# Softmax weights transposed by DMA instead of TensorE, attend in fp16 parts, sums divided out on the output

**Trace summary.** How to read it: one execution, slowest core, us unless ns; L and a number is a source line. 1 busy time by engine, 2 the same in 40 slices (tenths; PEclk the granted TensorE clock), 3 DMA queues, 4 the chain that set the end, 5 groups by cost and what they waited for, 6 DMA issues and landing times.

```text
span 491.2 us, 9375 instructions
## 1 busy us (share of the span) xinstructions
PE 429.0 (87%) x2767; PEld 295.9 (60%) x2767; DVE 413.1 (84%) x836; ACT 302.1 (62%) x582; POOL 243.4 (50%) x281
## 2 busy tenths in 40 slices
PE   3899999999999999999999999886535999999996
PEld 2677666566566566566566566554224677777775
DVE  2977798899899899899899899888788777777885
ACT  3867657657657656756766766756123866666671
POOL 3124353553553553553553553555354467776673
PEclk9999999999999999999999999999655999999999
DMA  8100230130130130130130130400000000000001
GB/s 241 48 23 21 76 85 23 55 85 23 53 85 21 53 85 21 53 85 21 53 85 21 53 85 21 123 19 1 0 1 0 0 0 0 0 0 1 1 0 44
DMA packets 38929, 20.55 MB, mean 42 GB/s; under 512 B 10368, under 2 KB 37504, under 8 KB 38912
## 3 DMA queue, kind: packets, MB, share of 16 engines
q1 hardware_dynamic: 38480, 18.75, 13.3%
q10 hardware_dynamic: 432, 1.57, 0.9%
HBM read 8.26 MB, written 0.52 MB: 18 GB/s over the span
## 4 chain that ended last, share of the span: by engine, by line
PE 46%; DVE 24%; issue 10%; ACT 8%; POOL 8%; DMA 2%; DVEq 0%; POOLq 0%; SPq 0%; ACTq 0%
DVE p_lo L1157 14%; PE ps L716 13%; PE ps L718 10%; PE ps L717 10%; POOL p_hi L386 8%; PE ps L809 4%; ACT prob L551 3%; PE ps L945 3%; ACT probT L559 3%; PE ps L810 3%; DMA tok<-in_ctx 2%; DVE xh L1073 2%; DVE sc L1142 1%; DVE p_rinv L1152 1%; DVE p_scaled L1149 1%
## 5 line engine op out<-in xcount | busy, mean ns | idle before, releaser
L386 POOL TENSOR_TENSOR p_hi<-prob,p_rinv 128x512 f16<-128x512 f32 x128 | 142.1, 1130 | 153.8 <-DVE p_rinv L1152 153.8
L1157 DVE SCALAR_TENSOR_TENSOR p_lo<-prob,p_rinv,p_hi 128x512 f16<-128x512 f32 x128 | 145.6, 1138 | 15.8 <-POOL p_hi L386 15.8
L551 ACT ACTIVATE prob<-sc,neg_max 128x512 f32<-128x512 f32 x128 | 92.2, 720 | 46.9 <-DVE neg_max L1142 45.1
L559 ACT ACTIVATE probT<-ps 128x512 f32<-128x512 f32 x128 | 75.3, 589 | 45.2 <-PE ps L810 45.2
L809 PE MATMUL ps<-ident,p_hi 128*128 128x128 f16 x512 | 72.6, 222 | 24.7 <-DVE p_lo L1157 24.5
L1142 DVE CUSTOM_DVE_ANT_0 sc<-ps,mask_add 128x512 f32<-128x512 f32 x128 | 87.1, 685 | 6.4 <-PE ps L718 2.1
L809 PEld LDWEIGHTS ps<-ident,p_hi 128*128 128x128 f16 x512 | 47.0, 98 | 69.3 <-DVE p_lo L1157 68.2
L810 PE MATMUL ps<-ident,p_lo 128*128 128x128 f16 x512 | 71.3, 220 | 0.0
L821 PE MATMUL ps<-probT,v_st 128*64 128x256 f32 x512 | 64.0, 393 | 1.8 <-ACT probT L559 1.8
L716 PE MATMUL ps<-kv_hi,q_hi 128*128 128x512 f32 x128 | 59.6, 466 | 0.0
L1340 DVE TENSOR_TENSOR h<-h,ps 128x1024 f32<-128x1024 f32 (+1 forms) x32 | 39.1, 1221 | 20.0 <-PE ps L945 19.1
(11 more groups left out here) (184 smaller groups left out, 781.2 us busy)
## 6 DMA issues: line engine op xcount, KB each, us to landing
v_st<-v_all SPq DMA_DIRECT2D x32, 256.0 KB, 2.7
m_st<-w_all SPq DMA_DIRECT2D x8, 256.0 KB, 2.4
wup_s<-in_L_ffn_W_up SPq DMA_DIRECT2D x8, 256.0 KB, 3.3
wdn_s<-in_L_ffn_W_down SPq DMA_DIRECT2D x8, 256.0 KB, 3.7
wkv_s<-in_L_xattn_Wkv ACTq DMA_DIRECT2D x2, 512.0 KB, 7.3
wo_st<-w_all SPq DMA_DIRECT2D x8, 128.0 KB, 2.0
x_in<-in_x SPq DMA_DIRECT2D x2, 256.0 KB, 8.3
wq_s<-in_L_xattn_Wq ACTq DMA_DIRECT2D x1, 512.0 KB, 8.1
```

Of the source, the lines that this page charges most:

```text
L386: pool.tensor_tensor(p_hi[:, t, :], prob[:, t, :], p_rinv[:, t:t + 1].broadcast_to([P, KEYS]), ALU.mult).then_inc(s_phi, 1)
L551: act.activation(prob[:, t, :], sc[:, t % 2, :], ACT.Exp, bias=neg_max[:, t:t + 1], scale=-1.0, accum_out=p_sum[:, t:t + 1]).then_inc(s_ex ...
L559: act.activation(probT[:, head, :, qt * P:(qt + 1) * P], ps[:, T_BANK + t % 2, :].rearrange("p (k c) -> p k c", k=KT), ACT.Copy).then_inc( ...
L1157: dve.scalar_tensor_tensor(out=p_lo[:, t, :], in0=prob[:, t, :], scalar=p_rinv[:, t:t + 1], in1=p_hi[:, t, :], op0=ALU.mult, op1=ALU.subtr ...
```

**Old kernel.**

| what | before |
|---|---|
| median of 3 runs | 492.75 us (492.19 to 492.75) |
| span of the profiled execution | 491.2 us |
| TensorE (PE) busy | 429.0 us (87%) |
| VectorE (DVE) busy | 413.1 us (84%) |
| ScalarE (ACT) busy | 302.1 us (62%) |
| GpSimd (POOL) busy | 243.4 us (50%) |
| low part of the weights, VectorE, 128 tiles | 145.6 us, 1138 ns each |
| chain that ended last | PE 46%, DVE 24%, ACT 8%, POOL 8% |

**Computes.**

```python
q = (ln @ Wq) * 64 ** -0.5                  # 4 x 256 x 1024
k, v = split(concat([xn, ln], 1) @ Wkv)     # 4 x 512 x 1024 each
attn = softmax(where(mask, q @ k.T, max_neg))       # by head, 256 x 512
out = layer_norm((attn @ v) @ Wout)
x = x + out
# experts: top 8 of 64 by x @ centroids.T, sigmoid weights
x = x + silu(x @ Ws_up) @ Ws_down + sum_e w_e * silu(x @ W_up[e]) @ W_down[e]
```

**Modification.** The weights stay unnormalised: ScalarE's exponential is shifted by ln 4096, and the high part (a copy, two tiles on ScalarE and two on GpSimd) and the low part (GpSimd) are fp16 in one tile of 128 x 1024. Four transposing DMAs a step, issued by SyncE, turn these tiles. Attend multiplies fp16 high and low parts of values and weights, 24 matmuls. The inverse sums are spread over the partitions by four matmuls with the identity, copied by ScalarE, and multiplied on the attention output by VectorE; project is one fp32 matmul. Values are split in fp16 parts in the opening, scaled by a range that is computed there. Attend of a step comes two steps after its scores; staging copies of values and weights are gone; the loop is written out on every engine. The selector of the experts is filled by ScalarE instead of GpSimd.

```diff
-            ("sc", [P, 2, KEYS], F32), ("prob", [P, TILES, KEYS], F32),
-            ("p_hi", [P, TILES, KEYS], F16), ("p_lo", [P, TILES, KEYS], F16),
-            ("probT", [P, 2, KT, S], F32), ("ao_hi", [P, S], F32R), ("ao_lo", [P, S], F32R),
+        (sc, prob, p16, pT, rinv_sb, ao), end2 = lay(step_base, [
+            ("sc", [P, TILES, KEYS], F32), ("prob", [P, TILES, KEYS], F32),
+            ("p16", [P, TILES, 2, KEYS], F16),
+            ("pT", [P, 2, 2, 2 * KT, QT, P], F16), ("rinv_sb", [P, S], F32), ("ao", [P, S], F32),
...
-        between = {1: ["t2"], 2: ["m1"], 3: ["t3", "m2"], 5: ["m3"], 7: ["q0"], 8: ["q1"], 9: ["q2"], 10: ["q3"], 13: ["s0"], 14: ["s1", "x0"], 16: ["x1"],
-                   17: ["s2", "i0"], 18: ["s3", "x2"], 20: ["x3"], 21: ["lo0"], 22: ["i2"], 23: ["lo1"],
-                   26: ["lo2"]}
+        between = {1: ["t2"], 2: ["m1"], 3: ["t3", "m2"], 5: ["m3"], 7: ["q0"], 8: ["q1"], 9: ["q2"], 10: ["q3"], 13: ["s0"], 14: ["s1"],
+                   16: ["s2", "b0"], 17: ["x0", "x1"], 18: ["s3", "b2"], 19: ["h0"], 20: ["x2"], 21: ["h1"], 23: ["x3"]}
         OPENING = [item for n in range(CHUNKS) for item in [f"v{n}"] + between.get(n, [])]
-        OPENING = [(item.rstrip("0123456789"), int(item.lstrip("vtmqsxilo"))) for item in OPENING]
+        OPENING = [(item.rstrip("0123456789"), int(item.lstrip("vtmqsxbh"))) for item in OPENING]
...
+            def turn_p(i, t):
+
+                sp.wait_ge(s_plo, i * TILES + t + 1)
+                if t == 0 and i >= 2:
+                    sp.wait_ge(s_av, i - 1)
+                sp.dma_start_transpose(pT[:, i % 2, t // QT, :, t % QT, :],
+                                       p16[:, t, :, :].rearrange("p a k -> p (a k)")).then_inc(s_turned[t], 16)
+
+            for i in range(STEPS):
+                for t in range(TILES):
+                    turn_p(i, t)
+                if i % B == 2:
+                    if i == 2:
+                        sp.wait_ge(s_maskadd, 1)
+                        sp.wait_ge(s_vlo, CHUNKS)
+                    load_experts(i // B)
...
+            def split_high(i, t):
+
+                pool.wait_ge(s_exp, i * TILES + t + 1)
+                if i:
+                    pool.wait_ge(s_turned[t], 16 * i)
+                pool.tensor_copy(p16[:, t, 0, :], prob[:, t, :]).then_inc(s_phi_pool, 1)
+
+            def split_low(i, t):
+
+                if t < 2:
+                    pool.wait_ge(s_phi_act, i * 2 + t + 1)
+                else:
+                    pool.wait_ge(s_phi_pool, i * 2 + t - 1)
+                pool.tensor_tensor(p16[:, t, 1, :], prob[:, t, :], p16[:, t, 0, :], ALU.subtract).then_inc(s_plo, 1)
+
+            for i in range(STEPS):
+                split_low(i, 0)
+                split_low(i, 1)
+                split_high(i, 2)
+                split_high(i, 3)
+                split_low(i, 2)
+                split_low(i, 3)
...
-            pool.memset(sel16[:, :, :], 0.0).then_inc(s_sel, 1)
...
-                pool.affine_select(out=sel16[:, :, :], in_=sel16[:, :, :], compare_op=ALU.not_equal,
-                                   fill=1.0 / RANGE16, base=-part * E, pattern=[[-1, E], [0, FF]],
-                                   channel_multiplier=1).then_inc(s_sel, 1)
...
+            def exp(i, t):
+                act.wait_ge(s_bias, i * 2 + t // 2 + 1)
+                if i:
+                    act.wait_ge(s_plo, (i - 1) * TILES + t + 1)
+                if i >= 2 and t == 0:
+                    act.wait_ge(s_rinv, i - 1)
+                act.activation(prob[:, t, :], sc[:, t, :], ACT.Exp, bias=p_bias[:, t:t + 1],
+                               scale=-1.0, accum_out=p_sum[:, i % 2, t:t + 1]).then_inc(s_exp, 1)
+
+            def split_high(i, t):
+
+                act.wait_ge(s_exp, i * TILES + t + 1)
+                if i:
+                    act.wait_ge(s_turned[t], 16 * i)
+                act.activation(p16[:, t, 0, :], prob[:, t, :], ACT.Copy).then_inc(s_phi_act, 1)
+
+            def take_inverse(i):
+
+                act.wait_ge(s_rb, i + 1)
+                if i:
+                    act.wait_ge(s_ao, i)
+                act.activation(rinv_sb[:, :], ps[:, Q_BANK, 0:S], ACT.Copy, scale=range_v[:, 7:8]).then_inc(s_rbsb, 1)
...
+                    act.activation(v16[:, n // 2, 0, n % 2 * 512:(n % 2 + 1) * 512], ps[:, v_bank(n), :], ACT.Copy,
+                                   scale=range_v[:, 6:7]).then_inc(s_vhi, 1)
...
+            for i in range(1, STEPS):
+                exp(i, 0)
+                exp(i, 1)
+                split_high(i, 0)
+                if i >= 2:
+                    take_inverse(i - 2)
+                exp(i, 2)
+                split_high(i, 1)
+                exp(i, 3)
+                if i <= STEPS - B:
+                    q_high(i + 3, (i - 1) % B)
...
+            def fill_selector(half):
+
+                cut = slice(half * E // 2, (half + 1) * E // 2)
+                act.activation(sel16[:, cut, :], pick16[:, cut].unsqueeze(2).broadcast_to([P, E // 2, FF]),
+                               ACT.Copy).then_inc(s_sel, 1)
...
-            def transpose_p(k, t):
-
-                pe.wait_ge(s_plo, k + 1)
-                if t >= 2:
-                    pe.wait_ge(s_pTsb, k - 1)
-                for j in range(KT):
-                    cut = slice(j * P, (j + 1) * P)
-                    o = ps[:, T_BANK + t % 2, cut]
-                    pe.matmul(o, p_hi[:, t, cut], ident16[:, :], start=True, stop=False)
-                    mm = pe.matmul(o, p_lo[:, t, cut], ident16[:, :], start=False, stop=True)
-                mm.then_inc(s_pT, 1)
...
+            def attend(i):
+
+                pair, b = i // B, i % B
+                for t in range(TILES):
+                    pe.wait_ge(s_turned[t], 16 * (i + 1))
+                if i:
+                    pe.wait_ge(s_ao, i)
+                terms = [(j, v, p) for v, p in ((0, 0), (0, 1), (1, 0)) for j in range(KT)]
+                for n, (j, v, p) in enumerate(terms):
                     for head in range(2):
                         cut = slice(head * DH, (head + 1) * DH)
-                        mm = pe.matmul(ps[cut, AV_BANK, 0:S], v_st[:, b, j, cut], probT[:, head, j, :],
-                                       start=(j == 0), stop=(j == KT - 1), skip_group_check=True)
+                        mm = pe.matmul(ps[cut, AV_BANK, 0:S],
+                                       v16[:, b * KT + j, v, pair * P + head * DH:pair * P + (head + 1) * DH],
+                                       pT[:, i % 2, head, p * KT + j, :, :].rearrange("p q c -> p (q c)"),
+                                       start=(n == 0), stop=(n == len(terms) - 1), skip_group_check=True)
                 mm.then_inc(s_av, 1)
...
+            def spread_inverse(i):
+
+                pe.wait_ge(s_rinv, i + 1)
+                pe.wait_ge(s_qlo, min(i + 5, STEPS))
+                if i:
+                    pe.wait_ge(s_rbsb, i)
+                for qt in range(QT):
+                    for head in range(2):
+                        t = head * QT + qt
+                        mm = pe.matmul(ps[head * DH:(head + 1) * DH, Q_BANK, qt * P:(qt + 1) * P],
+                                       p_rinv[:, i % 2, t:t + 1].broadcast_to([P, DH]), ident[:, :],
+                                       start=True, stop=True)
+                mm.then_inc(s_rb, 1)
+
+            def project(i):
+
+                pe.wait_ge(s_ao, i + 1)
+                pair, at = i // B, i % B * S
+                pe.matmul(ps[:, OUT_BANK + at // 512, at % 512:at % 512 + S], wo_s[:, pair, :], ao[:, :],
+                          start=False, stop=False, skip_group_check=True).then_inc(s_wout, 1)
...
+            for i in range(1, STEPS + 2):
+                if i < STEPS:
+                    score_step(i, 0)
+                    score_step(i, 1)
+                if i >= 2:
+                    spread_inverse(i - 2)
+                if i >= 3:
+                    project(i - 3)
+                if i < STEPS:
+                    score_step(i, 2)
+                    score_step(i, 3)
+                if i >= 2:
+                    attend(i - 2)
+                if i <= STEPS - B:
+                    pe.wait_ge(s_qlo, i + 3)
+                    if i >= 2:
+                        pe.wait_ge(s_rbsb, i - 1)
+                    queries((i + 3) // B, (i - 1) % B)
...
-            def split_low(k, t):
-
-                dve.wait_ge(s_phi, k + 1)
-                dve.scalar_tensor_tensor(out=p_lo[:, t, :], in0=prob[:, t, :], scalar=p_rinv[:, t:t + 1],
-                                         in1=p_hi[:, t, :], op0=ALU.mult, op1=ALU.subtract)\
-                   .then_inc(s_plo, 1)
...
+            def shift_range(i, t):
+
+                dve.wait_ge(s_masked, i * TILES + t + 2)
+                if i:
+                    dve.wait_ge(s_exp, (i - 1) * TILES + t + 2)
+                dve.tensor_scalar(p_bias[:, t:t + 2], neg_max[:, t:t + 2], LN_RANGE16, None, ALU.add)\
```

(226 more changed lines are left out.)

154 lines of the change are left out of this document (60 added, 94 removed).

**Estimate beforehand.** TensorE and VectorE were taken to bound the loop together; after the change TensorE, about 7 us, in a 7.5 us step. Sum: 492.75 - 53 (loop) - 6 (selector) + 10 (opening, end) = about 444 us, range 408 to 495.

**Effect.** New time over old: 0.9677, so faster.

The changed kernel takes 476.62 us (475.22 to 477.97, 4 runs) against 492.62 us; the ratio is 0.9677, 95% interval 0.9658 to 0.9697. It is 16 us faster. The forecast was 444 us in a range of 408 to 495.

A forecast was written before the change was run, and what follows sets the result against it.

The forecast's parts named there:

- the rival: Attention loop, theory B of the experiments: the transposing DMAs set the step; with half-sized transposes, kernel toward 415 us.
- the gain of the loop: Attention loop: step falls from about 9.2 to 7.5 us, 31 steps save 1.7 us each, 53 us.
- The estimates of the engines' work: Attention loop, per step: TensorE about 7 us, VectorE below 5, GpSimd about 6, ScalarE near 6.
- The doubt named: Attention loop: four 256 KB transposes a step on one DMA queue might be too slow; one plain copy landed after 2.7 us.
- break-even of 2.3 us a transpose: Attention loop: the 9.2 us step divided by its four transposes.
- the way to the slower side: Attention loop: transposes pass singly at 2.7 us, step 10.8 us, kernel about 540 us; chance of slower 0.14.
- The wait for a landed transpose: Attention loop: a tile is written again only when its transpose has landed, which adds waits; no separate size given.
- the opening: Before the loop: splitting the values in fp16 and computing their range costs about 5 us.
- The selector's move from GpSimd to ScalarE: Outside the loop: VectorE's expert input no longer shares its time with GpSimd's selector fill, gaining 6 us.
- The drain: End of the loop: the longer lag costs about 5 us.

**Why the prediction was right in direction and wrong in size.**

The outcome, 16 us faster where 49 were forecast, has one main cause: the attention loop is set by a chain of waits that closes on itself, and not by the busiest engine. A step went from 9.25 us to 8.65 us, though TensorE's work in it fell to about 6.5 us and VectorE's to 3.7 (27.79 and 15.78 us in a 37 us window). The first exponential of a step waited 3.84 us for a small VectorE instruction, its bias, which stood behind the mask of tile 2 and so behind the scores, the projection, the spread of the inverse sums and the copy of the queries out of PSUM. With the bias instructions left out, the kernel took 435.6 us and a step about 7.2 us. That the transposing DMAs set the step was the rival: with half of each tile turned the kernel took 475.1 us against 476.6, and the step stayed at 8.65 us.

- The prediction took TensorE's work, about 7 us, added about 0.5 us of waits for landed transposes, and so put the step at 7.5 us and the gain of the loop at 53 us: this is the step that failed. Its mechanism, that the busiest engine sets the pace, did not hold. TensorE's work was 6.5 us, the waits came to about 2.1 us of an 8.65 us step, and they were not waits for transposes; from the first to the last mask the kernel gained 21.4 us. What the sum lacked is the order of instructions on each engine: the diff puts the new bias behind mask 2, and the spread of inverse sums behind the queries. With the bias only moved ahead of mask 2 the kernel took 463.8 us, and the bias then lasted 1.14 us instead of 0.17, ending with GpSimd's subtraction. Leaving it out gave 28.2 us more. Both parts are needed: where it stood, and what holds it.
- The estimates of the engines' work were near: TensorE 7 us forecast, 6.5 measured; VectorE below 5, measured 3.7; GpSimd about 6, measured 5.8; ScalarE near 6, measured 5.0. GpSimd's number is partly luck: six instructions at the 1.13 us that was assumed give 6.8 us, and the sum is lower because a cast took 0.61 us where a low part took 1.16. Attend as 24 fp16 matmuls took 1.50 us, the spread 0.66.
- The doubt named was the DMA, with a break-even of 2.3 us a transpose. A transpose of 256 KB took 1.4 to 1.65 us of the queue's time (all its traffic on the mean, and the difference to the run with half of each tile turned), below it, and 3.2 us to land. So the way to the slower side did not open. The Trainium skill, page "Advanced Engine Details and Errata", section "X-Bar Transpose (TRN2)", has transposing DMAs as fast as regular ones. This case differs: the transposes moved 159 GB/s of queue time (16.77 MB in 105.4 us; the whole queue 185, 40.78 MB in 220.5 us), the plain traffic of the kernel before 287 GB/s (18.75 MB in 65.3 us), and the measurement decides. The packets of the transposes had 256 bytes, those of the plain traffic 487 on the mean, and no run tells the transposing from the packet size.
- The wait for a landed transpose before its tile is written again, named as a part of the waiting, is nearly absent: in the trace GpSimd's casts wait 1.1 us for it in all.
- Outside the loop: the opening cost 6.2 us (5 forecast). The selector's move from GpSimd to ScalarE gave about 9 us of the 12.0 us behind the loop (6 forecast); with it undone the kernel took 485.8 us. The drain cost 9.2 us (5 forecast); in the trace, attend waits 7.0 us for transposes, nearly all of it there, and the last product with the inverse sums starts at 343.5 us though its attend ended at 336.9, as VectorE's program has the layer norm of the first half ahead of it. No run tested the drain.

VectorE held by GpSimd has a rule in the Trainium skill, page "SBUF — State Buffer", section "SBUF: two separate sides": a GpSimd instruction and a VectorE instruction that runs in a two-port mode, or has two inputs in SBUF while GpSimd reads SBUF too, need one shared pair of ports; whichever starts first keeps it for the whole instruction, and the other blocks until it is free. The traces here agree: the bias took 1.14 us instead of 0.17, with the end at the end of GpSimd's subtraction, and with the selector filled on GpSimd again four VectorE instructions of 1.11 us in all took 8.5 us. In which mode they ran no trace shows.

**What to carry to other kernels.**

When a change takes work off the two busiest engines, follow one step around before dividing busy time by steps: from an instruction of step i to the same instruction of step i + 1, through each wait and each engine's program order. The sum of that loop, not the largest busy time, is the floor; a tiny instruction placed late in an in-order queue, or a PSUM bank shared by two uses, can be what closes it. A small VectorE instruction of the kind that was held here, a tensor_scalar from SBUF to SBUF, should not stand on such a loop beside a busy GpSimd. And when a new order makes a kernel slower, compare the granted clock of the same stretch before the order is blamed: with the queries' low part and the product moved behind masks 0 and 1 of the next step, the kernel took 516.9 us, and by the estimate from its trace nearly all of the loss was TensorE's lower clock.

**What the runs showed of the hardware that was not expected.**

- A VectorE instruction of 128x2 elements lasted 1.14 us instead of 0.17 while GpSimd subtracted, but the masking instruction beside it, which reads PSUM, kept its 0.68 us (675 to 692 ns over all 128), and so did the reciprocal just ahead of it, 128x4 from SBUF to SBUF, its 0.17 us (172 to 180 ns over all 32).
- Transposing DMAs, in packets of 256 bytes, took 1.5 to 1.8 times the queue time of plain ones, in packets of 487 on the mean, for the same bytes (185 to 159 against 287 GB/s).
- With the queries' low part moved behind masks 0 and 1 of the next step, TensorE stood idle 1.8 to 2.8 us once a step, and the granted clock of stretches of the loop was 0.81 to 0.87, with matmuls of 0.63 us instead of 0.39; in the changed kernel, whose longest idle time there was 1.45 us, it was 1.00 (2.4 GHz).
